# Two of three adjacency planes of a graph network kernel built in an earlier stage of it

## The chip, the cores and the metric

One core of a Trainium2 chip runs one program. The metric is the device time of one execution in microseconds; the time of a kernel is the median of its runs.

## What is computed

Four graph layers act on x, 3125 nodes of 128 features, each as x = x + layer(relu(layernorm(x))). All share one list of 100000 edges (src, dst, weight), sorted by dst. The first layer needs a softmax of the edge weights over the edges of each source:

```python
e = beta[0] * edge_weight
seg_max = jax.ops.segment_max(e, src, num_segments=n)
ex = jnp.exp(e - seg_max[src])
p = ex / jax.ops.segment_sum(ex, src, num_segments=n)[src]
h = jax.ops.segment_sum(norm_h[src] * p[:, None], dst, num_segments=n)
```

The second is two graph attention layers over the same edges and a loop at each node, the third three graph convolutions whose messages are weighted by `dinv[src] * edge_weight * dinv[dst]`, the fourth a mean over relations. The kernel turns the edge list into dense matrices of sources by destinations, in three planes: plane 0 sums the edge weights, plane 1 counts the edges (a loop at each node included), plane 2 sums the shares ex. The later layers read them as matmul operands.

## The kernel before

Nodes are cut into 25 tiles of 128 (NT), so there are 625 cells, a destination tile by a source tile. Each cell's edges are padded to chunks of 128; 1408 chunks (NCH) are provided in 11 blocks of 128 chunks (KB), more than are used. The stages that the change touches follow one another; each is a phase with an instruction stream for every engine, ordered by semaphores.

**cells** (line 249) counts each cell's edges, places the cells one behind the other in the order of cell numbers (`base`, lines 382 to 387), and from that computes each edge's slot (`m.place`), each chunk's cell (`cell`, lines 393 to 405), where each cell ends (`end`, `m.ends_row`), and for PE a table of words (`m.spot_row`): of every four chunks the accumulator spots, and how many cells must be freed before. POOL begins the scatter: an indirect DMA for each group of 128 edges writes them into `cells_dram` (the first 64, line 307).

**source_tops** (line 523) finds each source's largest e, exactly. POOL goes on with the scatter in `sort_edges` (lines 509 to 520; 742 indirect DMAs, line 517). Since edges arrive in the order of dst, a block of chunks is complete once a computed number of groups has landed. SP waits for that, loads the block's rows (`rows_of`, line 571), stores the prepared planes and loads them again in another shape (lines 592 to 600). ORDER puts the two last blocks, which are blank, first. DVE prepares a block (`prep`, lines 631 to 644): bits of the source number, and e in three bf16 parts. PE transposes the rows (line 696), from which ACT copies the ends and the weight to columns (`m.ends_col`, `m.w_col`, lines 683 and 684). Then come 16 steps of 8 chunks: two bf16 matmuls of 512 columns put into PSUM, for each pair of edges in a chunk, e if they have the same source and a very negative number if not ("alike", line 706), and DVE reduces this to the largest (line 666). PE runs ahead of DVE by three PSUM buffers. `tops_of` (lines 646 to 651) takes the maximum per source tile over a range of chunks, two operations for each of 25 tiles: most of it while the last groups still land, a range of 256 chunks behind the last block. The result is spread back to chunks (lines 669 to 716).

**edge_shares** (line 719) gathers each edge's top by one-hot matmuls and computes its share with an exponential; 44 parts of 32 chunks. The change leaves it as it is.

**dense** (line 793) builds the planes: 176 turns of 8 chunks (TURNS, BB). In `mark` (line 850) DVE makes for a turn one-hots of the source (`from_`, line 856) and the destination (`to` plane 1, line 855), each [128, 8, 128] in one operation, and multiplies the latter by the weights and the shares (lines 858 and 859); a ring of three turns lets it run ahead. PE adds, for each chunk, one fp32 matmul of 384 columns into the spot of its cell (line 898); spots are picked by register. ACT evicts two cells at a time, 768 columns, once their last chunk is summed (line 834), and refills the spots with zeros, or with the identity in plane 1 where the cell is on the diagonal (line 843). SP stores each cell, three planes of 128 columns (line 813). Eight spots (SPOTS), a PSUM bank each, and four staging buffers (STAGES) are in use.

What holds the order in dense are these lines:

```python
            for n in range(TURNS):
                mark(n)
...
                if k * G % BB == 0:
                    pe.wait_ge(marked, 4 * (n + 1))
                pe.wait_ge(freed, need)
```

The whole of the functions, with the line numbers of the profile:

## Time and profile before

| | us |
|---|---|
| median of 3 runs | 6569.89 |
| lowest, highest | 6562.38, 6572.55 |
| span of the profiled execution, from its first to its last instruction | 6569.3 |
| PE busy in it | 4443.9 (68%) |
| DVE busy | 3983.6 (61%) |
| ACT busy | 1581.7 (24%) |
| POOL busy | 1580.0 (24%) |

The profile comes from one execution, whose own time isn't listed apart from its span; the median lies 0.6 us above that. PE is TensorE's matmuls, PEld its weight loads, DVE VectorE, ACT ScalarE, POOL GpSimd, SP SyncE; SPq is SP's queue, which issues most DMAs. Busy shares are averages over stages with different limits, so the views below are taken stage by stage. Behind an instruction stands in brackets how long its engine sat idle before it, and what released it. A matmul of fp32 operands leaves two records.

### The profile page before, as it was taken

Reading aid. Unit: us, or ns where it says so; the run is one execution under the profiler, and the core shown is the slowest. Engines: PE = TensorE matmul, PEld = TensorE weight load, DVE = VectorE, ACT = ScalarE, POOL = GpSimd, SP = SyncE. Lnnn points to the kernel's source line nnn. Section 1 sums busy time; section 2 is a strip of 40 time slices with the busy share of each in tenths; the row PEclk is TensorE's granted clock in tenths of the full one; section 3 lists DMA queues with packets and bytes.
Section 4 is the critical chain, followed back from the end, with each engine's and each line's share of the span. In section 5 each row is a group of like instructions: output and inputs, shape, how many; then the busy total and the mean of one; then the engine's idle time right before and its main releaser. Section 6 shows DMA issues by size and latency. Waiting matters only on the chain. (4 is left out here: it accounts for less than half of the span.)

```text
span 6569.3 us, 52785 instructions
## 1 busy us (share of the span) xinstructions
PE 4443.9 (68%) x15998; PEld 2526.9 (38%) x15998; DVE 3983.6 (61%) x4424; ACT 1581.7 (24%) x1860; POOL 1580.0 (24%) x1634
## 2 busy tenths in 40 slices
PE   3611202249998998998888799788878887444443
PEld 1100000035554554895333289333334443333333
DVE  6621213879887876888999999899980010111112
ACT  0100000002689301444555410345540003000000
POOL 1677777300000000000000000000000002777776
PEclk9999999999999999557999955899999998555555
DMA  3100101072578316453333366233326656222222
GB/s 59 20 14 11 17 10 19 18 283 69 150 205 238 89 59 213 143 163 104 113 113 113 98 199 177 83 109 113 113 91 257 250 225 182 52 53 53 53 53 57
DMA packets 624212, 729.36 MB, mean 111 GB/s; under 512 B 96362, under 2 KB 556424, under 8 KB 604726
## 3 DMA queue, kind: packets, MB, share of 16 engines
q1 hardware_dynamic: 571812, 669.98, 33.2%
q0 software_dynamic: 52144, 56.00, 3.7%
q8 instruction: 158, 2.59, 0.2%
q14 instruction: 98, 0.79, 0.0%
HBM read 542.42 MB, written 183.38 MB: 110 GB/s over the span
## 5 line engine op out<-in xcount | busy, mean ns | idle before, releaser
L1100 POOL DMA_INDIRECT ring<-rel_dram,rel_pair x806 | 766.3, 951 | 4560.1 <-POOLq L68 4314.9
L898 PE MATMUL total<-to,from 128*128 128x384 f32 x2816 | 938.0, 491 | 33.9 <-issue 28.2
L1703 PE MATMUL sums<-acc,hw 128*64 128x392 f32 x2144 | 741.7, 502 | 137.4 <-DVE acc L1637 137.0
L1180 PE MATMUL total<-ring,onehot 128*128 128x128 f32 x1612 | 415.5, 439 | 584.9 <-DMA ring<-rel_dram,rel_pair 584.3
L517 POOL DMA_INDIRECT cells_dram<-rec,place x742 | 730.6, 985 | 226.0 <-issue 218.4
L898 PEld LDWEIGHTS total<-to,from 128*128 128x128 f32 x2816 | 522.9, 190 | 449.3 <-issue 121.7
L1135 DVE TENSOR_SCALAR onehot<-iota,loc_pair 128x128 f32<-128x128 f32 x806 | 183.6, 291 | 811.9 <-PE total L1180 811.9
L706 PE MATMUL alike<-right,left 18*128 18x512 bf16 x352 | 174.2, 616 | 733.6 <-DVE top L666 630.7
L1180 PEld LDWEIGHTS total<-ring,onehot 128*128 128x128 f32 x1612 | 357.3, 324 | 643.0 <-issue 642.9
L1703 PEld LDWEIGHTS sums<-acc,hw 128*64 128x64 f32 x2144 | 268.4, 137 | 577.1 <-issue 304.0
L1703 PE MATMUL sums<-p,hw 128*64 128x392 f32 x1056 | 377.5, 500 | 62.7 <-DVE p L1637 62.5
L1561 ACT ACTIVATE acc<-acc,a_src 128x1568 f32<-128x1568 f32 x200 | 320.5, 1602 | 352.2 <-DVE acc L1598 352.2
L1561 ACT ACTIVATE h<-h,a_src 128x1568 f32<-128x1568 f32 x200 | 320.4, 1602 | 351.9 <-DVE h L1598 351.9
L1768 PE MATMUL total<-strip,xl 128*128 128x512 f32 (+1 forms) x1050 | 403.6, 547 | 1.6 <-ACT xl L1775 1.6
L1598 DVE SCALAR_TENSOR_TENSOR h<-steep,a_src,flat 128x1568 f32<-128x1568 f32 x200 | 367.7, 1838 | 40.8 <-ACT steep L1528 40.8
L1450 DVE CUSTOM_DVE_ANT_0 acc<-row,mask 128x3136 f32<-128x3136 f32 x100 | 342.2, 3422 | 68.6 <-ACT mask L1380 59.4
L1598 DVE SCALAR_TENSOR_TENSOR acc<-steep,a_src,flat 128x1568 f32<-128x1568 f32 x200 | 367.5, 1837 | 0.0
L706 PEld LDWEIGHTS alike<-right,left 18*128 18x128 bf16 x352 | 27.5, 110 | 874.7 <-DVE top L666 729.2
L636 DVE CAST lo_i<-rows 128x128 int32<-128x128 f32 x11 | 3.2, 294 | 589.6 <-DMA rows<-cells_dram 589.4
L834 ACT ACTIVATE stage<-total 128x768 f32<-128x768 f32 x313 | 251.0, 802 | 452.5 <-PE total L898 452.2
L1450 DVE CUSTOM_DVE_ANT_0 dump<-row,mask 128x3136 f32<-128x3136 f32 x100 | 342.1, 3421 | 4.8 <-ACT mask L1380 4.1
L855 DVE TENSOR_TENSOR to<-iota,acc 128x1024 f32<-128x1024 f32 x176 | 215.6, 1225 | 146.3 <-PE total L898 146.1
(346 smaller groups left out, 5991.4 us busy)
## 6 DMA issues: line engine op xcount, KB each, us to landing
strip<-ac_dram SPq DMA_DIRECT2D x100, 1600.0 KB, 6.5
count<-ac_dram SPq DMA_DIRECT2D x200, 784.0 KB, 4.2
ac_dram<-stage SPq DMA_DIRECT2D x625, 192.0 KB, 2.5
lo_row<-lo_dram SPq DMA_DIRECT2D x44, 1024.0 KB, 7.0
h<-ac_dram SPq DMA_DIRECT2D x26, 1600.0 KB, 8.3
acc<-ac_dram SPq DMA_DIRECT2D x24, 1600.0 KB, 8.2
rel_dram<-rows SPq DMA_DIRECT2D x25, 1024.0 KB, 5.4
mask_dram<-mask SPq DMA_DIRECT2D x25, 800.0 KB, 5.2
```

The lines of the kernel that those rows point to most:

```text
L517: pool.indirect_dma_start(m.cells_dram[:, :], bass.IndirectOffsetOnAxis(ap=m.place[:, j:j + 1], axis=0), m.rec[:, j, :], None).then_inc(mo ...
L706: last = nc.tensor.matmul(out, left[:, :], right[q % 2][:, at0:at0 + 512], start=True, stop=True, skip_group_check=True)
L834: nc.scalar.activation(stage[:, i % STAGES, 0:n, :, :].rearrange("p c k d -> p c (k d)"), spots[:, spot:spot + n, 0:WIDTH], ACT.Copy).then ...
L855: v.tensor_tensor(to[:, b, :, 1, :], mid(m.iota[:, :], BB), bc(m.ends_col[:, 1, cols], P), ALU.is_equal).then_inc(marked, 1)
L898: nc.tensor.matmul(spots[:, at(spot), 0:WIDTH].rearrange("p o n -> p (o n)"), from_[:, n % RING, u, :], to[:, n % RING, u, :, :].rearrange ...
L1100: pool.indirect_dma_start(ring[:, j % SLOTS, :], None, m.rel_dram[:, :], bass.IndirectOffsetOnAxis(ap=m.rel_pair[:, j:j + 1], axis=0)).the ...
L1180: last = nc.tensor.matmul(total[:, at(col, D)], onehot[:, j % U, :], ring[:, j % SLOTS, :], start=False, stop=False, skip_group_check=True)
L1450: v.tensor_tensor_reduce(dump[i % 2][:, 0:2 * HALF], row[:, k, 0:2 * HALF], mask[T % MASKS][:, 0:2 * HALF], 1.0, -BIG, ALU.add, ALU.max, t ...
L1561: nc.scalar.activation(z[n % 4], z[n % 4], ACT.Exp, bias=a_src[:, 1, t, k:k + 1]).then_inc(exped, 1)
L1598: v.scalar_tensor_tensor(z[n % 4], steep[:, i % 2, kk, :], a_src[:, 0, t, k:k + 1], flat[:, i % 2, kk, :], ALU.add, ALU.max).then_inc(peak ...
L1703: last = nc.tensor.matmul(psum[kk * 2 * HC:(kk + 1) * 2 * HC, banks(i) + q, 0:PIECE], hw[:, t, k, :], p[n % 3][:, piece], start=t == 0, st ...
L1768: last = nc.tensor.matmul(total[:, cols], xl[:, t, :], into[:, cols], start=t == 0, stop=t == NT - 1)
```

## The change

The weight plane and the count plane (0 and 1) are now built in source_tops, and dense makes only the share plane (2).

- cells moves all cells back by the number of unused chunks (`gap`), so that the blank chunks are the first ones, and blocks can be taken in the order 0 to 10. Blank chunks belong to cell 0 and are summed like others.
- source_tops takes the blocks in that order. For each block, DVE prepares it, copies the columns from PSUM itself (`copy_columns`), marks four turns (LAG), and then takes 16 steps: wait for the alike matmuls of the step, reduce them, mark the turn four ahead as long as it lies in this block. `mark` has three operations now. PE sums four turns (`sum_turn`, eight fp32 matmuls of 256 columns), and then in each step does the alike matmuls and sums the turn four ahead. alike has two PSUM buffers, not three. All eight spots lie in four banks. ACT evicts and refills pairs of cells of 512 columns, and issues the stores itself, on its own queue.
- `tops_of(0)` covers blocks 0 to 9 ahead of the last block's preparation, `tops_of(1)` the last block.
- dense's `mark` makes `from_` as before, and for each of the eight chunks one tensor_scalar of 128 columns that compares with the destination and multiplies by the share. The matmuls have 128 columns; ACT evicts and refills 256 columns a pair, SP stores one plane.

```diff
@@ cells @@
-            sp.wait_ge(ends_out, 16)
+                sp.dma_start(m.gap_dram.rearrange("(p g) -> p g", g=1), gap_i[0:1, :]).then_inc(ends_out, 16)
+            sp.wait_ge(ends_out, 32)
...
+            step(v.tensor_scalar(gap[:, :], psum[0:NT, 2, 1:2], -1.0, float(NCH), ALU.mult, ALU.add))
+            step(v.tensor_copy(gap_i[:, :], gap[:, :]))
+            step(v.tensor_scalar(base[:, :], base[:, :], gap[:, 0:1], None, ALU.add))
...
-            step(v.tensor_scalar(cell[:, :], cell[:, :], -1.0, None, ALU.add))
+            step(v.tensor_scalar(cell[:, :], cell[:, :], -1.0, 0.0, ALU.add, ALU.max))
...
+            nc.tensor.matmul(psum[0:NT, 2, 1:2], ones[0:NT, 0:NT], upto[:, NT - 1:NT], start=True, stop=True).then_inc(summed, 1)
...
@@ source_tops @@
-    RANGES = [(0, (KB - 4) * P), ((KB - 4) * P, (KB - 2) * P), ((KB - 2) * P, NCH)]
-    ORDER = [KB - 2, KB - 1, *range(KB - 2)]
+    RANGES = [(0, (KB - 1) * P), ((KB - 1) * P, NCH)]
+    LAG = 4
...
+        from_, to = sb("from", [P, RING, BB, P]), sb("to", [P, RING, BB, 2, P])
+        stage, fresh, zeros_b = sb("stage", [P, STAGES, 2, 2, P]), sb("fresh", [P, 4, 2, P]), sb("zeros_b", [P, 512], BF16)
+        total = ps("total", [P, 4 * 512])
...
+        alike = ps("alike", [P, 2, 8, P])
...
+            for b in range(KB):
+                groups_needed = sp.value_load(until_row[0:1, b:b + 1], min_val=1, max_val=len(SORTED))
+                sp.wait_ge(landed, groups_needed)
+                sp.nop(nofuse=True)
...
+            def copy_columns(n):
+
+                cols = slice(n * P, (n + 1) * P)
+                dve.wait_ge(turned, n + 1)
+                v.tensor_copy(m.ends_col[:, :, cols], spare[:, 0:2 * P].rearrange("p (c e) -> p c e", c=2)).then_inc(copied, 1)
+                v.tensor_copy(m.w_col[:, cols], spare[:, 2 * P:3 * P]).then_inc(copied, 1)
+                dve.wait_ge(copied, 2 * (n + 1))
+
+            def mark(n):
+
+                b, cols = n % RING, slice(n * BB, (n + 1) * BB)
+                if n >= RING:
+                    dve.wait_ge(summed, (n - RING + 1) * BB)
+                v.tensor_tensor(to[:, b, :, 1, :], mid(m.iota[:, :], BB), bc(m.ends_col[:, 1, cols], P), ALU.is_equal).then_inc(marked, 1)
+                v.tensor_tensor(from_[:, b, :, :], mid(m.iota[:, :], BB), bc(m.ends_col[:, 0, cols], P), ALU.is_equal).then_inc(marked, 1)
+                dve.wait_ge(marked, 3 * n + 1)
+                v.tensor_tensor(to[:, b, :, 0, :], to[:, b, :, 1, :], bc(m.w_col[:, cols], P), ALU.mult).then_inc(marked, 1)
+
...
-            prep(0)
-            for n, b in enumerate(ORDER):
-                if n == KB - 2:
+            dve.wait_ge(tiles_in, 16)
+            for n in range(KB):
+                if n == KB - 1:
                     tops_of(0)
-                    tops_of(2)
-                    step(v.tensor_tensor(seg[:, 0, :], seg[:, 0, :], seg[:, 2, :], ALU.max))
-                    prep(n)
-                    prep(n + 1)
+                prep(n)
+                copy_columns(n)
+                for k in range(LAG):
+                    mark(16 * n + k)
                 for k in range(P // 8):
-                    i, c0 = n * P // 8 + k, b * P + k * 8
-                    if k == 12 and n + 1 < KB - 2:
-                        prep(n + 1)
+                    i, c0 = 16 * n + k, n * P + k * 8
                     dve.wait_ge(laid, i + 1)
-                    v.tensor_reduce(top[:, c0:c0 + 8], psum[:, i % 3, :, :], AX.X, ALU.max).then_inc(peaked, 1)
+                    v.tensor_reduce(top[:, c0:c0 + 8], alike[:, i % 2, :, :], AX.X, ALU.max).then_inc(peaked, 1)
+                    if k + LAG < P // 8:
+                        mark(i + LAG)
                 dve.wait_ge(peaked, (n + 1) * P // 8)
...
+            def end_of(i):
+
+                return act.value_load(m.ends_row[0:1, 2 * i + 1:2 * i + 2], min_val=1, max_val=NCH)
+
+            act.wait_ge(cleared, 3)
+            end = end_of(0)
+            for i, cs in enumerate(HALVES):
+                n, spot, slot = len(cs), cs[0] % SPOTS, i % STAGES
+                if i < len(HALVES) - 1:
+                    act.wait_ge(summed, end)
+                    act.nop(nofuse=True)
+                else:
+                    act.wait_ge(summed, NCH)
+                if i >= STAGES:
+                    act.wait_ge(stored[slot], 32 * (i // STAGES))
+                nc.scalar.activation(stage[:, slot, 0:n, :, :].rearrange("p c k d -> p (c k d)"), total[:, spot * FULL:(spot + n) * FULL],
+                                     ACT.Copy).then_inc(evicted, 1)
+                if i + 1 < len(HALVES) - 1:
+                    end = end_of(i + 1)
+                q = cs[0] + SPOTS
+                act.wait_ge(evicted, i + 1)
+                if q < NCELLS:
+                    on = [(q + k) // NT == (q + k) % NT for k in range(2)]
+                    one = 1 if on[1] else 2 if on[0] else 0
+                    nc.scalar.activation(total[:, spot * FULL:(spot + 2) * FULL], fresh[:, one:one + 2, :, :].rearrange("p c k d -> p (c k d)"),
+                                         ACT.Copy).then_inc(freed, 2)
+                for k, c in enumerate(cs):
+                    d, t = c // NT, c % NT
+                    act.dma_start(m.ac_dram[t][:, 0:2, d * P:(d + 1) * P], stage[:, slot, k, :, :]).then_inc(stored[slot], 16)
+            for k in range(STAGES):
+                act.wait_ge(stored[k], 16 * sum(len(cs) for cs in HALVES[k::STAGES]))
...
+            def sum_turn(n):
+
+                for k in range(n * BB // G, (n + 1) * BB // G):
+                    word, need = ahead
+                    if k * G % BB == 0:
+                        pe.wait_ge(marked, 3 * (n + 1))
+                    pe.wait_ge(freed, need)
+                    pe.nop(nofuse=True)
+                    for c in range(G):
+                        u = (k * G + c) % BB
+                        spot = pe.snap(((word >> (3 * c)) & (SPOTS - 1)) * FULL, min_val=0, max_val=(SPOTS - 1) * FULL)
+                        nc.tensor.matmul(total[:, at(spot, FULL)], from_[:, n % RING, u, :],
+                                         to[:, n % RING, u, :, :].rearrange("p k d -> p (k d)"), start=False, stop=False, skip_group_check=True).then_inc(summed, 1)
+                        if k + 1 < NCH // G:
+                            if c == 0:
+                                ahead[0] = word_of(k + 1)
+                            if c == G - 1:
+                                ahead[1] = need_of(ahead[0])
+
             for n in range(KB):
                 pe.wait_ge(rows_in[n % 2], 16 * (n // 2 + 1))
-                if n >= 2:
-                    pe.wait_ge(copied, n - 1)
+                pe.wait_ge(peaked, 16 * n)
                 for c in range(3):
-                    last = nc.tensor.transpose(tp[:, n % 2, c * P:(c + 1) * P], rows[:, n % 2, :, c], m.ident[:, :])
+                    last = nc.tensor.transpose(spare[:, c * P:(c + 1) * P], rows[:, n % 2, :, c], m.ident[:, :])
                 last.then_inc(turned, 1)
-                for q in range(n * PARTS, (n + 1) * PARTS):
-                    pe.wait_ge(part_in[q % 2], 16 * (q // 2 + 1))
-                    for i in range(q * per_part, (q + 1) * per_part):
-                        if i >= 3:
-                            pe.wait_ge(peaked, i - 2)
-                        for half in range(2):
-                            at0 = (i - q * per_part) * 8 * P + half * 512
-                            out = psum[:, i % 3, half * 4:half * 4 + 4, :].rearrange("p u e -> p (u e)")
-                            last = nc.tensor.matmul(out, left[:, :], right[q % 2][:, at0:at0 + 512], start=True, stop=True, skip_group_check=True)
-                        last.then_inc(laid, 1)
+                for k in range(LAG):
+                    sum_turn(16 * n + k)
+                for k in range(P // 8):
+                    i = 16 * n + k
+                    q = i // per_part
+                    if k % per_part == 0:
+                        pe.wait_ge(part_in[q % 2], 16 * (q // 2 + 1))
+                    if i >= 2:
+                        pe.wait_ge(peaked, i - 1)
+                    if k == 1:
+                        pe.wait_ge(copied, 2 * (n + 1))
+                    for half in range(2):
+                        at0 = (i - q * per_part) * 8 * P + half * 512
+                        out = alike[:, i % 2, half * 4:half * 4 + 4, :].rearrange("p u e -> p (u e)")
+                        last = nc.tensor.matmul(out, left[:, :], right[q % 2][:, at0:at0 + 512], start=True, stop=True, skip_group_check=True)
+                    last.then_inc(laid, 1)
+                    if k + LAG < P // 8:
+                        sum_turn(i + LAG)
...
@@ dense @@
-                    sp.dma_start(m.ac_dram[t][:, :, d * P:(d + 1) * P], stage[:, i % STAGES, c % 2, :, :]).then_inc(stored[i % STAGES], 16)
+                    sp.dma_start(m.ac_dram[t][:, 2, d * P:(d + 1) * P], stage[:, i % STAGES, c % 2, :]).then_inc(stored[i % STAGES], 16)
...
-                nc.scalar.activation(stage[:, i % STAGES, 0:n, :, :].rearrange("p c k d -> p c (k d)"), spots[:, spot:spot + n, 0:WIDTH],
-                                     ACT.Copy).then_inc(evicted, 1)
+                nc.scalar.activation(stage[:, i % STAGES, 0:n, :], spots[:, spot:spot + n, 0:P], ACT.Copy).then_inc(evicted, 1)
...
+                    nc.scalar.activation(spots[:, spot:spot + 2, 0:P], zeros[:, :, :], ACT.Copy).then_inc(freed, 2)
...
-                v.tensor_tensor(to[:, b, :, 1, :], mid(m.iota[:, :], BB), bc(m.ends_col[:, 1, cols], P), ALU.is_equal).then_inc(marked, 1)
                 v.tensor_tensor(from_[:, b, :, :], mid(m.iota[:, :], BB), bc(m.ends_col[:, 0, cols], P), ALU.is_equal).then_inc(marked, 1)
-                dve.wait_ge(marked, 4 * n + 1)
-                v.tensor_tensor(to[:, b, :, 0, :], to[:, b, :, 1, :], bc(m.w_col[:, cols], P), ALU.mult).then_inc(marked, 1)
-                v.tensor_tensor(to[:, b, :, 2, :], to[:, b, :, 1, :], bc(m.share_col[:, cols], P), ALU.mult).then_inc(marked, 1)
-
-            v.memset(fresh[:, :, :, :], 0.0).then_inc(cleared, 1)
+                for u in range(BB):
+                    c = n * BB + u
+                    v.tensor_scalar(to[:, b, u, :], m.iota[:, :], m.ends_col[:, 1, c:c + 1], m.share_col[:, c:c + 1],
+                                    ALU.is_equal, ALU.mult).then_inc(marked, 1)
+
...
-                    nc.tensor.matmul(spots[:, at(spot), 0:WIDTH].rearrange("p o n -> p (o n)"), from_[:, n % RING, u, :],
-                                     to[:, n % RING, u, :, :].rearrange("p k d -> p (k d)"), start=False, stop=False, skip_group_check=True).then_inc(summed, 1)
+                    nc.tensor.matmul(spots[:, at(spot), 0:P].rearrange("p o n -> p (o n)"), from_[:, n % RING, u, :], to[:, n % RING, u, :],
+                                     start=False, stop=False, skip_group_check=True).then_inc(summed, 1)
```

## Rows read from the trace of the kernel before

**Rows 1.** Windows, source_tops and dense: engines' busy us (instructions), clock, DMA share, GB/s

```profile
264.40:1322.00 1057.60, 189.30 (x393) 35.10 (x393) 366.99 (x608) 7.36 (x23) 731.57 (x743) 1.00 0.11 17
...
1456.00:2441.00 985.00, 941.00 (x2824) 523.63 (x2821) 814.75 (x705) 493.06 (x622) 0.00 (x0) 1.00 0.45 128
```

The engines' columns are PE, PEld, DVE, ACT and POOL.

**Rows 2.** Scatter, preparation (ns min/median/max, first and last start us); start of edge_shares

```profile
L517 POOL DMA_INDIRECT cells_dram<-rec,place x742: 954/959/1827, 265.5 to 1221.0; - x186
...
L636 DVE CAST lo_i<-rows x11: 230/244/447, 281.6 to 1235.3; 128x128 int32<-128x128 f32 x11
...
1228.41 0.25 DVE L636 CAST lo_i<-rows 128x128 int32<-128x128 f32 x1 [12.12 <-DMA rows<-cells_dram]
...
1324.85 1.68 DVE L750 TENSOR_SCALAR hot<-lo_row,pcol 128x1024 bf16<-128x1024 bf16 x4 [6.45 <-DMA lo_row<-lo_dram]
```

**Rows 3.** Timeline of dense: start us, us, engine, line, operation, tiles, shapes, count

```profile
1699.81 22.42 PE L898 MATMUL total<-to,from 128*128 128x384 f32 x69
...
1703.56 1.23 DVE L855 TENSOR_TENSOR to<-iota,acc 128x1024 f32<-128x1024 f32 x1 [0.53 <-PE total L898]
...
1704.70 1.22 DVE L856 TENSOR_TENSOR from<-iota,acc 128x1024 f32<-128x1024 f32 x1
```

**Rows 4.** Timeline of the last blocks of source_tops: alike and its reduce

```profile
1242.90 7.90 PE L706 MATMUL alike<-right,left 18*128 18x512 bf16 x16 [13.61 <-DMA right<-edge_rows_dram]
...
1243.97 36.41 DVE L666 TENSOR_REDUCE top<-alike 128x8 f32<-128x1024 f32 x32 [1.93 <-PE alike L706]
```

**Rows 5.** First marks and sums of dense; PE after idle time, with the clock around

```profile
1462.79 1.22 DVE L859 TENSOR_TENSOR to<-to,acc 128x1024 f32<-128x1024 f32 x1
...
1464.46 5.90 PE L898 MATMUL total<-to,from 128*128 128x384 f32 x13 [5.45 <-DVE to L859]
...
L898 PE MATMUL total<-to,from x2816: 486/486/1004, 1464.5 to 2430.4; 128*128 128x384 f32 x188
...
4866.00:4874.00 8.00, 6.25 (x32) 3.25 (x31) 2.10 (x2) 1.67 (x4) 0.00 (x0) 1.00 0.01 2
4881.00:4884.00 3.00, 2.58 (x13) 1.74 (x11) 0.00 (x0) 0.38 (x1) 0.00 (x0) 0.50 0.00 0
...
4880.63 2.96 PE L1692 MATMUL sums<-ident,shared 128*64 128x128 f32 x13 [6.23 <-DVE shared L1620]
```

**Rows 6.** Timeline: the next block's preparation; tops_of at 896 columns and at 256

```profile
1235.33 0.24 DVE L636 CAST lo_i<-rows 128x128 int32<-128x128 f32 x1 [0.21 <-DVE back L1191]
...
1153.09 0.63 DVE L650 TENSOR_SCALAR other<-tile_row 128x896 bf16<-128x896 f32 x1
...
1154.89 0.63 DVE L650 TENSOR_SCALAR other<-tile_row 128x896 bf16<-128x896 f32 x1
...
1299.52 0.29 DVE L650 TENSOR_SCALAR other<-tile_row 128x256 bf16<-128x256 f32 x1
...
1300.31 0.18 DVE L669 TENSOR_TENSOR seg<-seg 128x25 f32<-128x25 f32 x1
```

**Rows 7.** Timeline of a later stage: tensor_scalar with two column operands

```profile
2595.88 6.49 DVE L1064 TENSOR_SCALAR h<-x,mv,rstd 128x128 f32<-128x128 f32 x25
```

**Rows 8.** Stores; evictions late in dense; line 834 and 898 in 2000 to 2170 us

```profile
L813 SPq DMA_DIRECT2D ac_dram<-stage x625: 512/629/1915, 1476.1 to 2431.5; - x157
...
2050.74 0.81 ACT L834 ACTIVATE stage<-total 128x768 f32<-128x768 f32 x1
...
2052.40 0.79 ACT L834 ACTIVATE stage<-total 128x768 f32<-128x768 f32 x1
...
2000.00:2170.00 170.00, 82.08 (x103) 1.00 0.85 239
...
2000.00:2170.00 170.00, 151.09 (x411) 69.85 (x412) 1.00 0.85 239
```

**Rows 9.** Timeline of cells: an indirect DMA of POOL beside an operation of DVE

```profile
197.91 3.49 DVE L436 TENSOR_TENSOR h<-h,var 128x3200 f32<-128x3200 f32 x1
...
198.53 3.70 POOL L307 DMA_INDIRECT cells_dram<-rec,place  x1 [0.30 <-issue]
```

More of the change, by code:

```diff
@@ L520, in sort_edges @@
     nc.gpsimd.sem_inc(landed, R)
+TURNS = NCH // BB
+RING = 3
+STAGES = 4
+HALVES = [range(c, min(c + 2, NCELLS)) for c in range(0, NCELLS, 2)]
+FULL = 2 * P
 def source_tops(nc, m):
-    RANGES = [(0, (KB - 4) * P), ((KB - 4) * P, (KB - 2) * P), ((KB - 2) * P, NCH)]
-    ORDER = [KB - 2, KB - 1, *range(KB - 2)]
+    RANGES = [(0, (KB - 1) * P), ((KB - 1) * P, NCH)]
+    LAG = 4
     with phase(nc) as (sb, ps, sem, block_):
@@ L542, in source_tops @@
-        psum = ps("alike", [P, 3, 8, P])
-        tp = ps("tp", [P, 2, 512])
+        seg, seg_row, of_tile = sb("seg", [P, 2, NT]), sb("seg_row", [NT, P]), dump[0:NT, :]
+        all_rest, all_back = top, tile_row
+        last_tile, tile_all_i, tile_all = sb("last_tile", [KB, 1]), m.src_pair[0:KB, :], m.w_pair[0:KB, :]
+        below, until, until_i, until_row = dump[0:KB, 0:NPP], sb("until", [KB, 1]), sb("until_i", [KB, 1], I32), sb("until_row", [1, KB], I32)
+        gap_i, gap, first, blank = sb("gap_i", [KB, 1], I32), sb("gap", [KB, 1]), sb("first", [KB, 1]), sb("blank", [KB, 1])
@@ L625, in _ @@
             dve.wait_ge(code_turned, 1)
-            step(v.tensor_copy(left[:, :], tp[0:ROWS, 0, 0:P]))
+            step(v.tensor_copy(left[:, :], spare[0:ROWS, 0:P]))
             v.nop().then_inc(coded, 1)
-            dve.wait_ge(tiles_in, 16)
-            step(v.tensor_scalar(of_tile[:, :], tile_row[0:NT, :], m.pcol[0:NT, 0:1], None, ALU.is_equal))
             def prep(n):
@@ L686, in _, with word_of, need_of @@
+            for k in range(STAGES):
+                act.wait_ge(stored[k], 16 * sum(len(cs) for cs in HALVES[k::STAGES]))
         @block.tensor
         def _(pe):
+            def word_of(k):
+                return pe.value_load(m.spot_row[0:1, k:k + 1], min_val=SPOTS ** G, max_val=(NCELLS + 1) * SPOTS ** G - 1)
+            def need_of(word):
+                return pe.snap(word >> (3 * G), min_val=1, max_val=NCELLS)
+            pe.wait_ge(cleared, 2)
+            for b in range(4):
+                last = nc.tensor.matmul(total[:, b * 512:(b + 1) * 512], zeros_b[:, 0:P], zeros_b[:, :], start=True, stop=False, skip_group_check=True)
```

124 lines of the change are left out of this document (52 added, 72 removed).

## The prediction

> **What bounds the kernel now.** First view: busy time by stage [rows 1]. Three stages bear on the change, one after the other: source_tops from 264 to 1322 us, edge_shares up to 1456, which stays as it is, and dense, 985 us up to 2441. In source_tops POOL is busy 732 of 1058 us, DVE 367, PE 189 and ACT 7; in dense PE is busy 941 of 985 and DVE 815.
>
> Second: what ends each stage. source_tops waits for the scatter: 742 indirect DMAs, the first and last of which start at 265.5 and 1221.0 us, and the preparation of the last blocks starts at 1228.41, right behind [rows 2]. All else in that stage lies in the gaps between blocks, and PE and DVE idle most of it. dense is bound by PE: 69 records (two for each fp32 matmul) take 22.42 us on end, so a matmul of 384 columns takes 0.65 us and a turn of eight 5.2, and DVE's four one-hot operations, 1.14 us from start to start, wait for PE in each turn [rows 3]. 384 columns at 4 cycles and 2.4 GHz are 0.64 us: the time goes with columns.
>
> The change moves two thirds of dense's columns and three of its four one-hot operations a turn into a stage where PE and DVE idle. Whether they fit there hangs on the order in which the two engines go through them.
>
> **The order of the new turns.** For each k of a block, DVE waits for alike k, reduces it and marks turn k+4. PE does alike k, then the eight sums of turn k+4, then alike k+1. The sums of turn k+4 wait for its marks; these stand behind reduce k on DVE, which needs alike k. Alike k+1 stands behind those sums on PE, and reduce k+1 needs it. So neither engine ever runs ahead: LAG shifts both queues by the same four turns, and the ring of three buffers is of no use. A turn costs the sum of both engines' parts, not the larger one:
> - alike, from its first matmul to the reduce: 1242.90 to 1243.97 [rows 4], 1.07 us;
> - the reduce: 32 in 36.41 us [rows 4], 1.13;
> - three marks: 3 x 1.14 and 0.08 to the end of the last [rows 3], 3.50;
> - marks to first sum: 1464.46 against 1462.79 + 1.22 [rows 5], 0.45;
> - eight sums of 256 columns: 8 x 0.65 x 256/384, 3.44 at 2.4 GHz and 6.88 at 1.2.
>
> With PE at the higher level that is 9.6 us, at the lower one 13.0. PE would idle 5.1 us in each turn (reduce, marks, hand-over). Where it idled 6.23 us now, the granted clock was 1.00 before and 0.50 behind it; and in dense's first burst matmuls took up to 1004 ns, then 486 [rows 5]. So I expect each burst of sums to begin low and end high, take the middle, **11.3 us a turn**, and keep both ends for the range.
>
> **A block.** Preparation: 1228.41 to 1235.33 [rows 2, 6], 6.9 us. Two column copies, from ACT to DVE: 384 elements, between nothing and the 1.13 us of the 1024-element reduce; 0.7. Four lead-in turns: first marks and hand-over 3.9, one burst between the levels 5.2, three at 3.44; 19.4. The block's stores and loads hide there. Twelve turns in step. Four reduces behind: 1.07 + 4 x 1.13, 5.6. Together 32.6 + 12 x 11.3 = 168.2, and 11 blocks (blank ones are not skipped) 1850 us. The scatter delivers nine blocks in some 955 us [rows 2], 106 each, so from the fourth block on nobody waits for it: the processing sets the end.
>
> Uncovered besides: tops_of(0) over 1280 columns. A pair costs 1.80 us at 896 columns and 0.79 at 256 [rows 6], so 2.41 at 1280 and, for tops_of(1), 0.59 at 128; 25 of each are 75 us. The tail, from 1300.31 to edge_shares' first one-hot at 1324.85 [rows 2, 6], stays: 24.5.
>
> ACT now evicts and refills a pair of cells in 1.66 us at 768 columns [rows 8], between that and two thirds of it at 512; and it issues two stores a pair itself, which cost SP 0.51 and 0.63 [rows 8], ahead of the next eviction. So 1.1 to 2.8 us a pair; I take 2.2. Where 103 evictions stand against 411 matmul records [rows 8] cells have one chunk and a turn four pairs: 8.8 us. That fits into 11.3, but not into lead-in turns: some 13 us more in each of the last three blocks, 40. A store's landing is hidden by four stages, and costs ACT its wait if that cover goes.
>
> First preparation at 281.6 as now [rows 2]: 281.6 + 1850 + 75 + 24.5 + 40 = 2271 against 1324.85, **+946 us**. What is added to cells (three operations on 25 partitions, one tiny matmul, a DMA beside another) and the memsets and bank clearing brought forward lie below 3 us, and nothing is taken for them.
>
> **dense.** A turn on DVE is one one-hot of 1024 elements, 1.14, and eight tensor_scalar of 128 with two column operands; that form runs 25 in 6.49 us [rows 7], 0.256 each: 3.2 us. PE's eight sums of 128 columns are 1.7 us at the higher level, 3.4 at the lower. I take 3.25, x 176 = 572. Start (8.5 us to the first matmul) and end (about 10) stay, 19 [rows 1, 5]. In one-chunk turns SP's issues, 4 x 1.14, could take over: between 0 and 70 us, 20. So 611 against 985, **-374 us**.
>
> By the Trainium skill (VectorE: DVE Perf Modes, the section on the TRN2 errata) a 128-column fp32 tensor_scalar at two elements a cycle takes an estimated (58 + 64)/0.96 = 127 ns; by that dense would be an estimated 180 us shorter and the sum 6960. The row's 0.256 us is of this very form and I go by it; the page's figure gets no chance of its own.
>
> **Sum.** 6569.3 + 946 - 374 = 7141 us. 6569.3 is the profiled execution's span; the median of the runs is 6569.89, so the two may stand for each other. edge_shares and what follows dense don't change.
>
> **Rivals.**
> (a) PE stays at its higher level through the idle time: 9.6 a turn, 11 x 12 x 1.7 = 225 us less, 6916, and 6876 with nothing for ACT. Against it stands the fall behind 6.23 us of idling.
> (b) PE never leaves the lower level here: 13.0 a turn, 225 more, 7366.
> (c) **Faster**: marks and sums do overlap, and a turn is DVE's 4.6 us. Then the scatter ends the stage: a block costs DVE 7.6 + 16 x 4.6 = 81; the one before the last arrives 106 us ahead of 1228, is done at 1203, tops_of(0) at 1263, the last at 1344, edge_shares begins at 1384: +59, and 6254 in all. Something else enters there. While DVE multiplied two SBUF operands for 3.49 us, POOL's indirect DMA took 3.70 us, not 0.96 [rows 9]; trains of marks could stretch the scatter from one DMA in 1.26 us to one in two marks, 2.28. 160 turns x 3.42 us of marks would pass 240 instead of 434: up to 245 us, 6499. (c) decides below 7.3 us a turn, where the stage grows by no more than dense's 374. The program order speaks against it: even the higher level gives 9.6.
> The Trainium skill (SBUF — State Buffer, "Who interferes with whom") has a DVE instruction with two SBUF inputs contend with GpSimd's reads of SBUF, yet its probe saw tensor_tensor stall no DMA. The row shows such a stall. By the probe (c) comes out at its lower end, by the row up to its upper one; in the main case the scatter has some 700 us to spare and both are hidden.
> (d) ACT sets the turn where cells have one chunk: if a pair cost 3.5 us (its 2.8, and a wait for a store), a turn would take 14, 2.7 more in some 50 turns, and longer lead-ins: 200 us, 7340.
> (e) The turns take another order on the chip than I read, with a change near nothing: no row shows how.
>
> **Chances.** Main case 0.66; (a) 0.11; (b) 0.09; (d) 0.07; (c) 0.04; (e) 0.03. About 0.2%, 13 us, is what a measurement can tell from no change. Slower 0.93, same 0.02, faster 0.05 ((c) and a third of (e)). The range runs from (a) with the lower bounds of ACT and dense, 6840, to (b) with dense's upper, 7390; it leaves out (c), (e) and the outer ends of (b) and (d).
>
> **What would show it.** Right: source_tops ends near 2270, with POOL's last scatter before 1500; PE idles some 5 us ahead of each eight sums, released by DVE's third mark; each reduce waits for PE; reduces come 11 us apart; the granted clock goes up and down in that stage; dense takes some 610 us with DVE busy throughout. Wrong: reduces 5 us apart in the inner turns, or a scatter that still ends the stage; and if a turn is as forecast but the clock stays at one level, only the size is off.

## The result and the profile after

| | before | after |
|---|---|---|
| median, us (runs beside each other) | 6571.22 | 7354.76 |
| lowest, highest | 6562.38, 6573.30 | 7348.70, 7367.23 |
| span of the profiled execution | 6569.3 | 7350.8 |

The change makes the kernel slower: ratio 1.1197, 95% interval [1.1181, 1.1212]. 7141 was forecast, 214 us below the median, inside the range of 6840 to 7390.

First the stages, as windows of the kernel after (the columns as in [rows 1]): the stage up to edge_shares, and dense.

```profile
264.00:2336.00 2072.00, 1130.04 (x3209) 759.91 (x3208) 972.99 (x1074) 372.59 (x622) 834.56 (x739) 0.72 0.18 48
2466.00:3229.00 763.00, 593.25 (x2823) 463.48 (x2822) 577.74 (x1585) 232.88 (x622) 0.00 (x0) 0.89 0.20 58
```

In the first of the two no engine is busy for much more than half of the time: PE 1130 us of 2072, DVE 973, POOL 835. Dense fell from 985 us to 763, by 222, and there DVE is busy 578 of 763 and PE 593. The timeline of the kernel after shows a turn of the first stage (start us, us, engine, line, operation, what the engine waited for):

```profile
1499.16 1.23 DVE L697 TENSOR_REDUCE top<-alike 128x8 f32<-128x1024 f32 x1 [6.76 <-PE alike L805]
1500.30 1.22 DVE L674 TENSOR_TENSOR to<-iota,acc 128x1024 f32<-128x1024 f32 x1
1501.43 1.22 DVE L675 TENSOR_TENSOR from<-iota,acc 128x1024 f32<-128x1024 f32 x1
1502.56 1.22 DVE L677 TENSOR_TENSOR to<-to,acc 128x1024 f32<-128x1024 f32 x1
...
1504.22 6.90 PE L777 MATMUL total<-to,from 128*128 128x256 f32 x16 [5.10 <-DVE to L677]
...
1511.05 1.03 PE L805 MATMUL alike<-right,left 18*128 18x512 bf16 x4
...
1511.69 4.71 DVE L697 TENSOR_REDUCE top<-alike 128x8 f32<-128x1024 f32 x4 [7.91 <-PE alike L805]
```

Reduce, three marks, sums, alike, reduce: each begins where the last ended. DVE idles 7 to 8 us while PE works, PE idles 5.10 while DVE does, and from reduce to reduce it is 12.5 us here. One line's wait says how often, in the view by source line of the reduce:

```profile
L697 DVE TENSOR_REDUCE top<-alike x176: 1214/1225/1226, 304.1 to 2304.7; 128x8 f32<-128x1024 f32 x176
its engine sat idle before it (us, times) until:
  PE alike L805: 1073.4, 143
```

143 of the 176 reduces wait for PE: all but 33, three of the four behind the last turn in each of 11 blocks. The scatter and the one-hots of edge_shares in the same view, first and last start behind the durations, against [rows 2]:

```profile
L523 POOL DMA_INDIRECT cells_dram<-rec,place x742: 957/962/2015, 260.0 to 1322.4; - x186
...
L849 DVE TENSOR_SCALAR hot<-lo_row,pcol x176: 478/481/489, 2346.8 to 2463.0; 128x1024 bf16<-128x1024 bf16 x176
```

The last indirect DMA starts at 1322.4, 101 us later than before, and nobody waits for it. edge_shares begins 1022 us later (2346.8 against 1324.85) and dense gives back 222 of that; the span grew by 781.5, so some 18 us are gained elsewhere: about 12 in edge_shares and 6 behind dense.

Dense itself, two half turns in the timeline, and rows by source line:

```profile
2701.87 1.54 PE L982 MATMUL total<-to,from 128*128 128x128 f32 x8 [0.51 <-issue]
...
2703.03 1.23 DVE L944 TENSOR_TENSOR from<-iota,acc 128x1024 f32<-128x1024 f32 x1 [0.81 <-PE total L982]
...
2703.92 1.57 PE L982 MATMUL total<-to,from 128*128 128x128 f32 x8 [0.51 <-issue]
2704.17 2.14 DVE L947 TENSOR_SCALAR to<-iota,acc 128x128 f32<-128x128 f32 x8
```

```profile
L982 PEldq ALU_OP  x2464: 36/36/36, 2473.0 to 3215.1; - x190
L982 PEldq FUSED_REGOPS  x1408: 46/46/46, 2473.1 to 3215.2; - x176
...
L961 PEldq TENSOR_LOAD <-spot_row x352: 295/301/449, 2465.7 to 3212.3; - x176
L961 PEldq FUSED_REGOPS  x352: 151/151/151, 2466.2 to 3212.7; - x176
...
L947 DVE TENSOR_SCALAR to<-iota,acc x1408: 336/341/349, 2470.6 to 3206.6; 128x128 f32<-128x128 f32 x176
```

Four sums (eight records) take 1.55 us, then PE idles 0.51 us for "issue", that is, while it waits for nothing that the profile shows. Its own queue (PEldq in the rows) also carries register work: 2464 + 1408 instructions that work out the places of 1408 sums, and 352 reads of a word with a range test. A turn is two of these halves. From the first tensor_scalar to the last lie 175 turns and seven eighths, so a turn takes (3206.6 - 2470.6) / 175.9 = 4.18 us on average, and DVE, whose own part is 3.2, waits for PE.

### The profile page after: what moved, and what is told of

Read it like the earlier page. It is cut to its first block and busy times, and to the rows that moved or that the text cites. A ratio compares the mean times of both kernels' runs of the same rounds, so it can differ in the third digit from the quotient of the medians.

```text
span 7350.8 us, 68238 instructions
## 1 busy us (share of the span) xinstructions
PE 5033.6 (68%) x18817; PEld 3186.4 (43%) x18820; DVE 4352.4 (59%) x5783; ACT 1688.6 (23%) x2460; POOL 1687.6 (23%) x1634
## 5 line engine op out<-in xcount | busy, mean ns | idle before, releaser
L777 PE MATMUL total<-to,from 128*128 128x256 f32 x2816 | 1016.6, 535 | 875.3 <-DVE to L677 852.3
L777 PEld LDWEIGHTS total<-to,from 128*128 128x128 f32 x2816 | 732.2, 274 | 1171.9 <-issue 1038.9
L523 POOL DMA_INDIRECT cells_dram<-rec,place x742 | 837.7, 1129 | 225.8 <-issue 217.6
L697 DVE TENSOR_REDUCE top<-alike 128x8 f32<-128x1024 f32 x176 | 213.3, 1224 | 1073.4 <-PE alike L805 1073.4
L982 PE MATMUL total<-to,from 128*128 128x128 f32 x2816 | 590.1, 347 | 156.5 <-issue 148.0
L982 PEld LDWEIGHTS total<-to,from 128*128 128x128 f32 x2816 | 462.6, 217 | 284.7 <-issue 246.6
L728 ACT ACTIVATE stage<-total 128x512 f32<-128x512 f32 x313 | 186.8, 597 | 1675.8 <-PE total L777 1653.9
L947 DVE TENSOR_SCALAR to<-iota,acc 128x128 f32<-128x128 f32 x1408 | 376.0, 342 | 0.0
```

Of the source, the lines that this page charges most:

```text
L523: pool.indirect_dma_start(m.cells_dram[:, :], bass.IndirectOffsetOnAxis(ap=m.place[:, j:j + 1], axis=0), m.rec[:, j, :], None).then_inc(mo ...
L697: v.tensor_reduce(top[:, c0:c0 + 8], alike[:, i % 2, :, :], AX.X, ALU.max).then_inc(peaked, 1)
L777: nc.tensor.matmul(total[:, at(spot, FULL)], from_[:, n % RING, u, :], to[:, n % RING, u, :, :].rearrange("p k d -> p (k d)"), start=False ...
L947: v.tensor_scalar(to[:, b, u, :], m.iota[:, :], m.ends_col[:, 1, c:c + 1], m.share_col[:, c:c + 1], ALU.is_equal, ALU.mult).then_inc(marke ...
L982: nc.tensor.matmul(spots[:, at(spot), 0:P].rearrange("p o n -> p (o n)"), from_[:, n % RING, u, :], to[:, n % RING, u, :], start=False, st ...
```

## The experiments

The kernel before, measured beside each of these, had medians between 6559 and 6573 us; an interval stands where a kernel ran four or five times. The kernels with a mark less, with half sums, with fixed places and the kernel before with more marks ran once each. Kernels are compared with the one that they were derived from.

**Order of PE's queue alone.** The sums of a turn stand one step later in PE's queue: behind alike k come the sums of turn k+3, whose marks DVE made before reduce k. Nothing else changes.

```diff
-                for k in range(LAG):
+                for k in range(LAG - 1):
                     sum_turn(16 * n + k)
...
-                    if k + LAG < P // 8:
-                        sum_turn(i + LAG)
+                    if k + LAG - 1 < P // 8:
+                        sum_turn(i + LAG - 1)
```

> Only the order of TensorE's queue in the middle stage is changed: the eight sums of a turn stand three steps ahead of the similarity matmul instead of four, VectorE's marks stay four ahead. Theory (the two engines take turns because each waits for what the other has just done): sums of turn k+3 now run beside the reduction of turn k and the marks of turn k+4, so a turn falls from 11.9 us to the longer of VectorE's 4.7 us and TensorE's alike 1.0 plus eight sums 3.4 to 6.9 us, that is 4.7 to 8 us; 132 turns give back 510 to 950 us, the first one-hot of the next stage moves from 2347 us to 1400 to 1840 us, and the kernel takes 6400 to 6840 us. Rival (the order costs nothing; the sums are slow by the clock or by memory): turn 11 to 12 us, kernel 7300 to 7400 us.

Measured: 6722.04 us, ratio 1.024 [1.0223, 1.0257], 633 us below the kernel after. Windows from 400 to 760 us, and rows by source line of the scatter and of edge_shares' one-hots:

```profile
400.00:760.00 360.00, 291.12 (x1121) 187.98 (x1119) 302.07 (x298) 34.76 (x58) 296.25 (x210) 0.93 0.15 35
```

```profile
L523 POOL DMA_INDIRECT cells_dram<-rec,place x742: 954/959/2014, 264.2 to 1451.1; - x186
...
L849 DVE TENSOR_SCALAR hot<-lo_row,pcol x176: 477/481/488, 1697.8 to 1816.3; 128x1024 bf16<-128x1024 bf16 x176
```

PE and DVE are now both busy over 80% of the window, at a granted clock of 0.93. The mean from the first to the thirteenth reduce of a block is 5.1 to 5.3 us in the first eight blocks, against 11.9. The alternation was a matter of order, and the rival (the order costs nothing) is out. Two new bounds appear. Blocks now take 96 us where nothing holds them, so the scatter, whose last DMA starts at 1451.1, sets the pace from the sixth to the tenth (176 of the 187 us that PE waits for rows in the stage). And in the last three blocks a turn takes 6.8 to 7.6 us. The timeline shows on what:

```profile
1571.83 0.69 PE L777 MATMUL total<-to,from 128*128 128x256 f32 x2 [1.06 <-ACT total L737]
1571.86 0.60 ACT L728 ACTIVATE stage<-total 128x512 f32<-128x512 f32 x1 [0.40 <-issue]
...
1572.87 1.56 PE L777 MATMUL total<-to,from 128*128 128x256 f32 x6 [0.34 <-issue]
1573.56 0.60 ACT L728 ACTIVATE stage<-total 128x512 f32<-128x512 f32 x1 [0.41 <-PE total L777]
```

PE waits for ACT to refill spots. ACT takes 1.70 us from one evicted pair to the next, and four pairs a turn are 6.8.

**One mark less.** Plane 0 of the sums is left zero.

```diff
-                dve.wait_ge(marked, 3 * n + 1)
-                v.tensor_tensor(to[:, b, :, 0, :], to[:, b, :, 1, :], bc(m.w_col[:, cols], P), ALU.mult).then_inc(marked, 1)
...
-                        pe.wait_ge(marked, 3 * (n + 1))
+                        pe.wait_ge(marked, 2 * (n + 1))
```

> The kernel after without the third mark of a turn in the middle stage (the weighted one-hot; plane 0 of the sums is left zero). Theory (VectorE and TensorE strictly in turn): each of 132 turns, and most of 44 lead-in turns, is shorter by that instruction's 1.13 to 1.23 us, so 150 to 210 us less: 7145 to 7205 us. Rival (TensorE alone sets the turn and the marks lie beside it): 0, 7350 us.

**Half the columns in a sum.** The count plane is left out of the sums.

```diff
-                        nc.tensor.matmul(total[:, at(spot, FULL)], from_[:, n % RING, u, :],
-                                         to[:, n % RING, u, :, :].rearrange("p k d -> p (k d)"), start=False, ...
+                        nc.tensor.matmul(total[:, at(spot, P)], from_[:, n % RING, u, :], to[:, n % RING, u, 0, :], start=False, ...
```

> The kernel after with sums of 128 columns instead of 256 in the middle stage (the count plane is left out of the sums; marks, evictions and stores as they are). Theory (strictly in turn): a turn is shorter by half of its eight sums, 2.5 to 3.4 us, in 132 turns and most of 44 lead-in turns: 330 to 600 us less, 6750 to 7020 us. Rival (VectorE sets the turn): 0, 7350 us. If the sums cost the weight load and the issue and not their columns: under 100 us less.

Measured: 7150.77 and 7178.31 us, 204 and 176 below the kernel after; the second misses the 330 to 600 us that theory gave it. Both engines' parts count, as theory says: take time from either and the kernel is shorter. The sizes say more. Windows from 700 to 1500 us of the kernel after, of the one with two marks and of the one with half sums:

```profile
700.00:1500.00 800.00, 461.60 (x1306) 312.20 (x1305) 356.51 (x357) 107.88 (x180) 490.23 (x438) 0.72 0.15 38
```

```profile
700.00:1500.00 800.00, 473.56 (x1478) 322.45 (x1479) 318.69 (x335) 143.78 (x240) 420.31 (x414) 0.81 0.20 50
```

```profile
700.00:1500.00 800.00, 393.33 (x1484) 293.48 (x1484) 409.26 (x415) 144.23 (x241) 527.86 (x449) 0.67 0.20 50
```

The granted clock (third column from the right) is 0.72 after, 0.81 with a mark less and 0.67 with half the columns. So a mark less gives more than its own 1.13 us, and a turn falls from 11.9 to 10.3: from reduce to first sum it is 3.95 us on average instead of 5.09, and from there to alike 5.71 instead of 6.19. Half the columns give less than expected, 1.7 us a turn where 2.5 to 3.4 were. The timeline of the half sums:

```profile
1203.29 0.79 PE L777 MATMUL total<-to,from 128*128 128x128 f32 x2 [5.10 <-DVE to L677]
1204.26 3.62 PE L777 MATMUL total<-to,from 128*128 128x128 f32 x14 [0.17 <-issue]
1207.81 0.60 PE L804 MATMUL alike<-right,left 18*128 18x512 bf16 x2
```

Of two records that make a sum, each starts 213 ns behind the last through most of such a burst. With 256 columns, in the kernel after, it is 427 ns in the first part of a burst and 216 at its end, the lower and the higher level of the granted clock. At the lower level half the columns take half the time, but the half sums stay at that level to the end. And 16 x 0.213 = 3.4 us are less than the 4.5 from first sum to alike (1203.29 to 1207.81). The rest are wider gaps between sums, which may be the register work that dense shows below; no run separates that from the clock.

**The marks and the scatter, in the kernel before.** Three marks that nothing reads, behind each reduce of nine blocks.

```diff
                     v.tensor_reduce(top[:, c0:c0 + 8], psum[:, i % 3, :, :], AX.X, ALU.max).then_inc(peaked, 1)
+                    if n < KB - 2:
+                        dve.wait_ge(idled, 3 * (16 * n + k))
+                        for q in range(3):
+                            v.tensor_tensor(idle[:, q, :, :], mid(m.iota[:, :], BB), bc(m.ident[:, 0:BB], P), ALU.is_equal).then_inc(idled, 1)
```

> The kernel before, with three more one-hots of 1024 elements behind each reduction in the first nine blocks of the scatter stage, written to a scratch tile that nothing reads (two SBUF operands each, as the marks of the changed kernel). VectorE has room for them (4.6 us of a turn of 6.5 us). Theory (two SBUF operands on VectorE hold up GpSimd's indirect DMAs): 1 to 1.7 us more for each of 144 turns, the scatter's DMA at 1180 to 1320 ns on average instead of 985, kernel 150 to 250 us longer: 6720 to 6820 us. Rival (such instructions hold up no DMA; what stretched the scatter in the changed kernel was something else): mean 985 to 1010 ns, kernel within 30 us of before.

Measured: 6870.96 us, 298 above before. The mean of a scatter DMA is 1365 ns, so 742 x (1365 - 985) = 282 us of it are there. Timeline:

```profile
430.74 3.48 DVE L671 TENSOR_TENSOR idle<-iota,ident 128x1024 f32<-128x1024 f32 x3
430.82 1.96 POOL L517 DMA_INDIRECT cells_dram<-rec,place  x1 [0.30 <-issue]
...
433.08 1.97 POOL L517 DMA_INDIRECT cells_dram<-rec,place  x1 [0.30 <-issue]
...
435.36 0.96 POOL L517 DMA_INDIRECT cells_dram<-rec,place  x1 [0.30 <-issue]
```

Three marks pass, and the two DMAs beside them take 1.96 us instead of 0.96. Behind the marks it is 0.96 again. The price is larger than expected, 2.0 us a turn (282 / 144) instead of 1 to 1.7. By the Trainium skill (SBUF — State Buffer, "Who interferes with whom") a DVE instruction with two SBUF inputs contends with GpSimd instructions that read SBUF: these rows agree. The probe reported there saw tensor_tensor stall no DMA; for an indirect DMA the 1.96 us say otherwise.

**One mark in another form**, on top of the changed order.

```diff
-                dve.wait_ge(marked, 3 * n + 1)
-                v.tensor_tensor(to[:, b, :, 0, :], to[:, b, :, 1, :], bc(m.w_col[:, cols], P), ALU.mult).then_inc(marked, 1)
+                for u in range(BB):
+                    c = n * BB + u
+                    v.tensor_scalar(to[:, b, u, 0, :], m.iota[:, :], m.ends_col[:, 1, c:c + 1], m.w_col[:, c:c + 1],
+                                    ALU.is_equal, ALU.mult).then_inc(marked, 1)
```

> The kernel of e1_order with the third mark of a turn made another way: eight tensor_scalar of 128 columns (iota equal to the end, times the weight; one SBUF tensor and two columns) in place of one tensor_tensor of 1024 that multiplies two SBUF tensors. VectorE's turn grows from 4.7 to about 5.6 us, still under the 6 to 7.4 us that TensorE takes there. Theory (instructions with two SBUF tensors hold up GpSimd's scatter, the third mark most): the scatter's DMA falls from 1298 ns on average to 1000 to 1070, the last starts at 1235 to 1290 us instead of 1451, the wait for rows (187 us in e1_order) to under 60, and the kernel takes 6540 to 6620 us. Rival (any marks of that length, or the traffic itself, stretch the scatter): mean 1270 to 1350 ns, kernel 6700 to 6780 us.

Measured: 6661.53 us, ratio 1.0129 [1.0114, 1.0145], 61 below the changed order alone (73 by the ratios); the scatter's mean is 1203 ns and its last DMA starts at 1381.6. The direction is the theory's, the size is missed: 100 us or more were expected. Timeline, POOL and DVE together in order of time:

```profile
609.45 2.38 DVE L678 TENSOR_SCALAR to<-iota,acc 128x128 f32<-128x128 f32 x8
609.53 0.96 POOL L523 DMA_INDIRECT cells_dram<-rec,place  x1 [0.31 <-issue]
610.80 1.00 POOL L523 DMA_INDIRECT cells_dram<-rec,place  x1 [0.30 <-issue]
...
611.53 1.21 DVE L674 TENSOR_TENSOR to<-iota,acc 128x1024 f32<-128x1024 f32 x1
612.10 2.60 POOL L523 DMA_INDIRECT cells_dram<-rec,place  x1 [0.30 <-issue]
...
612.66 1.21 DVE L675 TENSOR_TENSOR from<-iota,acc 128x1024 f32<-128x1024 f32 x1
```

Beside the tensor_scalars DMAs take 0.96 and 1.00 us: the form with one SBUF tensor holds up next to nothing. But the DMA that starts in the first of the two remaining marks is held through both, 2.60 us. So two marks in a row keep most of the price of three, and the third one's share was set too high.

**tops_of(0) between the turns.** 25 pairs over nine blocks, one pair a turn in the last two blocks, on top of that.

```diff
-    RANGES = [(0, (KB - 1) * P), ((KB - 1) * P, NCH)]
+    RANGES = [(0, (KB - 2) * P), ((KB - 2) * P, NCH)]
...
-                if n == KB - 1:
-                    tops_of(0)
                 prep(n)
...
                         mark(i + LAG)
+                    if n >= KB - 2:
+                        j = 16 * (n - KB + 2) + k
+                        tops_of(0, range(j, min(j + 1, NT)))
```

> The kernel of e7_scalar_mark, and the tile maxima over the first nine blocks, 25 pairs of VectorE instructions, stand one pair a turn in the last two blocks, not in one train of 60 us ahead of the last block. Theory (in the train TensorE waits; in the turns VectorE has time to spare beside the sums): 40 to 60 us less than e7_scalar_mark. Rival (VectorE's turn of 5.6 plus 2.2 us is then longer than TensorE's, so the work only moves): under 20 us less.

Measured: 6612.58 us, ratio 1.0065 [1.0051, 1.0078], 49 below, as theory says: most of the train's 60 us were on the path.

**What sets dense's turn.** In the kernel after, sums go to places fixed in the program and evictions read zeros; the share plane is left out of the output. Once without reading words, once with.

```diff
-                nc.scalar.activation(stage[:, i % STAGES, 0:n, :], spots[:, spot:spot + n, 0:P], ACT.Copy).then_inc(evicted, 1)
+                nc.scalar.activation(stage[:, i % STAGES, 0:n, :], zeros[:, 0:n, :], ACT.Copy).then_inc(evicted, 1)
...
-                    spot = pe.snap((word >> (3 * c)) & (SPOTS - 1), min_val=0, max_val=SPOTS - 1)
-                    nc.tensor.matmul(spots[:, at(spot), 0:P].rearrange("p o n -> p (o n)"), ...
+                    nc.tensor.matmul(spots[:, (k * G + c) % SPOTS, 0:P], ...
```

> The kernel after; in the later stage with the share plane alone TensorE's sums go to PSUM places fixed in the program: no words read into registers, no place worked out, no wait for a free place; ScalarE copies zeros instead of sums, so the share plane is left out of the output. Theory (the 0.5 us of issue behind every four sums make the 4.2 us turn there): the turn falls to VectorE's 3.2 to 3.4 us, the stage from 763 to 590 to 620 us, the kernel to 7180 to 7210 us. Rival (weight loads and matmuls of 128 columns set the turn): stage 740 to 770 us, kernel 7330 to 7360 us.

> The kernel of e3_fixed_spots, but TensorE still reads a word into a register for every four sums and waits for a free place by it; only the place of each sum is fixed (the share plane is left out of the output as there). Theory (the register load of the word, 0.3 us and its range test 0.3 us, is the idle half microsecond behind each four sums): the later stage keeps 700 to 763 us, kernel 7290 to 7355 us. Rival (working out a place for each sum and addressing by register is what costs): stage 590 to 640 us, kernel 7180 to 7240 us.

Measured: 7217.47 and 7211.2 us, 137 and 144 below the kernel after. Timeline without the words:

```profile
2601.20 2.05 PE L977 MATMUL total<-to,from 128*128 128x128 f32 x16 [1.13 <-DVE to L947]
2602.21 2.12 DVE L947 TENSOR_SCALAR to<-iota,acc 128x128 f32<-128x128 f32 x8
2604.26 1.21 DVE L944 TENSOR_TENSOR from<-iota,acc 128x1024 f32<-128x1024 f32 x1
2604.39 1.83 PE L977 MATMUL total<-to,from 128*128 128x128 f32 x14 [1.13 <-DVE to L947]
```

Now the turn is 3.19 us (2601.20 to 2604.39), DVE never waits and PE does: the 3.25 of the prediction. For the first run theory holds. For the second it falls: with the words still read, the gain is the same (a stage of 615 us against 610, where it was 763). The idle half microsecond sits behind the word read, but what carries the turn over DVE's 3.2 us is the sum of all register work, and removing the places' part is enough to bring the turn near DVE's (3.36 us on average). In both kernels evictions no longer touch PSUM, so a part of that kind isn't separated here; the next two runs keep it.

On top of tops_of between the turns, one read of two words for eight sums:

```diff
-                return pe.value_load(m.spot_row[0:1, k:k + 1], min_val=SPOTS ** G, max_val=(NCELLS + 1) * SPOTS ** G - 1)
+                return nc.values_load_multi_w_load_instructions(m.spot_row[0:1, k:k + 2], engines=[mybir.EngineType.PE], min_val=SPOTS ** G,
+                                                                max_val=(NCELLS + 1) * SPOTS ** G - 1)[1]
```

> The kernel of e8_tops_between; in the later stage with the share plane alone TensorE reads two words into registers with one load for every eight sums, in place of one word for every four; the places are still worked out for each sum. Theory (the 4.2 us turn there is the sum of TensorE's own register work: two word reads of 0.5 us, eight sums of 0.32 us with their place, and the waits): one read less takes 0.4 to 0.5 us from a turn, which stays above VectorE's 3.2 us; 176 turns give 65 to 95 us, the kernel takes 6515 to 6550 us, 0.3 to 0.9% less than the kernel before. Rival (a read of two words costs as much as two reads, or the place alone sets the turn): 0 to 20 us less, 6590 to 6615 us.

Measured: 6595.96 us, ratio 1.0055 [1.0041, 1.0069], which can't be told from the 1.0065 of the kernel that it is derived from; dense's turn stays at 4.18 us. That is the rival. Of its two halves (a read of two words costs as much as two reads, or the place alone sets the turn) a row by source line shows the first:

```profile
L964 PEldq TENSOR_LOAD <-spot_row x176: 529/547/688, 1705.7 to 2449.2; - x176
```

It is 547 ns for two words, 301 for one. The second half isn't excluded by that. The other way, one register instruction less for three of four sums:

```diff
-                    spot = pe.snap((word >> (3 * c)) & (SPOTS - 1), min_val=0, max_val=SPOTS - 1)
-                    nc.tensor.matmul(spots[:, at(spot), 0:P].rearrange("p o n -> p (o n)"), ...
+                    grain = 512 >> (3 * c)
+                    wide = max(P // grain, 1)
+                    spot = pe.snap(word & ((SPOTS - 1) << (3 * c)), min_val=0, max_val=(SPOTS - 1) << (3 * c))
+                    place = total[:, :].rearrange("p (s n) -> p s n", n=grain)[:, at(spot, wide), 0:min(grain, P)]
+                    nc.tensor.matmul(place.rearrange("p o n -> p (o n)"), ...
```

> The kernel of e8_tops_between; in the later stage the place of a sum is cut out of its word by a mask alone and used as an offset in units of 512, 64, 8 or 1 columns, so three sums of four need one register instruction less on TensorE's queue (no shift); the same sums go to the same places. Theory (the queue issues one instruction every 0.1 us, and register work for the places is what keeps the turn at 4.2 us over VectorE's 3.2 us): 6 instructions of 0.1 us less a turn, 3.55 to 3.7 us, 176 turns give 85 to 110 us; the kernel takes 6500 to 6530 us, 0.5 to 1% less than the kernel before. Rival (the word reads and the weight loads set the turn, register work lies beside them): stage unchanged, kernel 6590 to 6615 us.

Measured: **6501.07 us, ratio 0.9916 [0.9903, 0.993]**, 1.5% of the kernel before, some 98 us, below the same kernel with shifts, and 0.8% below the kernel before. Rows by source line, and the timeline of dense:

```profile
L988 PEldq ALU_OP  x1408: 32/32/36, 1724.9 to 2364.4; - x176
...
L950 DVE TENSOR_SCALAR to<-iota,acc x1408: 334/341/348, 1722.5 to 2356.0; 128x128 f32<-128x128 f32 x176
...
L852 DVE TENSOR_SCALAR hot<-lo_row,pcol x176: 477/481/489, 1587.6 to 1714.9; 128x1024 bf16<-128x1024 bf16 x176
```

```profile
2102.14 1.36 PE L988 MATMUL total<-to,from 128*128 128x128 f32 x8 [0.38 <-issue]
...
2103.92 1.36 PE L988 MATMUL total<-to,from 128*128 128x128 f32 x8 [0.43 <-issue]
```

1056 register instructions fewer (2464 to 1408, six a turn), and a turn of 3.60 us, (2356.0 - 1722.5) / 175.9, where it was 4.18: 0.097 us for each. Register work on PE's queue does set this turn. Against the kernel before, edge_shares now begins 263 us later (1587.6 against 1324.85) and dense takes some 330 us less.

## Why the prediction was right or wrong

- **The order of the turns: right, and shown.** DVE and PE alternate; with PE's queue shifted by one turn they overlap, and a turn falls to 5.1 to 5.3 us in the first eight blocks.
- **The size of a turn: 11.93 us in most blocks instead of 11.3**, that is 0.63 x 12 x 11 = 83 us. From reduce to first sum it is 5.09 us on average, as forecast (1.13 + 3.50 + 0.45). The mis-sized term is the burst of sums: 6.19 from first sum to alike (5.3 to 6.9), nearer to the lower level's 6.88 than the 5.16 halfway. Alike to reduce was too large the other way, 0.64 (1511.05 to 1511.69) instead of 1.07, and hides 0.4 of it. The rest of a block is some 1.6 us longer, 17 in all. ACT, with a pair in 1.70 us instead of 2.2, costs 22 us in the lead-in turns of the last three blocks instead of 40, and the start is 7 us earlier. Together these make up, within 1 or 2 us, the 76 us by which edge_shares begins later than forecast. tops_of(0) took its 60 us.
- **Dense: the step that failed**, the term that takes 3.25 us a turn from DVE and 1.7 to 3.4 for PE. The DVE part is right: a one-hot, and eight tensor_scalars in 2.14 us, with starts 0.256 us apart. The estimated 127 ns each that the prediction worked out from the Trainium skill (VectorE: DVE Perf Modes, the section on the TRN2 errata) for two elements a cycle is not what these rows show, and the row decides. But PE takes 4.18, since the prediction priced its sums by columns alone, as in the kernel before, where sums of 0.65 us hid the queue's register work. The stage is 152 us longer than forecast, 763 instead of 611: the larger part of the miss. 76 + 152, less 12 at edge_shares and 6 behind dense, is the 210 us between 7141 and the span.
- **Why the time still lies in the range** is in part luck: the room above 7141 was left for the clock of (b), and of it only 24 us, from 7366 to 7390, for dense.
- **SP's issues** in dense were given 20 us; no view shows DVE or PE waiting for them.
- **Rival (c), both its halves, is in the main what the changed order shows**: marks and sums overlap, the scatter sets the pace of blocks from the sixth to the tenth, and marks stretch it, from a last start at 1221.0 to 1451.1, 230 us (up to 245 were said). ACT's limit in the last blocks, which was rival (d)'s mechanism, adds to it there. As (c) prices it the total is 6254 to 6499; with dense's 152 us, 6406 to 6651, and measured 6722.
- **Rivals (a) and (b)** are two ends of a clock that lay between: 0.72 over the stage.
- Of the signs named, dense with DVE busy throughout did not come: 578 of 763 us, and 171 of its 176 one-hots waited for PE.

## What to carry to other kernels

When two engines pass work back and forth, write down for one turn what each instruction in either queue needs; a lag that shifts both queues equally buys nothing, and one step less on one of them took 633 us here. When matmuls are made narrower, count what else stands in TensorE's queue: register instructions of 0.1 us apiece were hidden behind 384 columns and set the pace at 128. Work that is moved beside a GpSimd scatter should be looked at by its number of SBUF operands, not only by its time.

## What the hardware showed that was not expected

- The same sums of 256 columns cost less when PE idles less: the granted clock was 0.93 with overlapped queues, 0.81 with alternating ones and a mark less, and 0.72 with alternating ones, in the windows shown. With alternating queues and half the columns it was 0.67.
- A register load of two words takes 547 ns against 301 for one.
- An indirect DMA that starts beside a two-operand VectorE instruction can be held through the next one as well: 2.60 us instead of 0.96.
